# Adaptive conv stack and routed FFN on eight cores: flat step lists per engine, split setup transfers, modulation weights sent once

### Which function is being tuned?

```python
def layer(x, style, w, b, mw, mb, typ):           # four of them: same, upsample, same, downsample
    s = style @ mw.T + mb                          # 64 channel scales for each batch
    weight = SCALE * w * s[:, None, :, None]
    demod = rsqrt(sum(weight ** 2, axis=(2, 3)) + EPS)
    return conv_or_blurred_conv(x, weight * demod, typ) + b

def ffn(x):                                        # x: rows of 1024
    logits = x @ gate_w.T + expert_bias            # 4 experts
    one_hot = eye(4)[argmax(logits)]
    base = x @ W_up.T                              # 1024 x 1024
    z = einsum('nh,erh->ner', x, lora_A)           # rank 8
    d = einsum('ner,ehr->neh', z, lora_B)
    return base + einsum('neh,ne->nh', d, one_hot)

out = x + ffn(layer(layer(layer(layer(x)))))       # x: 64 x 64 x 1024
```

### What does the change do?

The four modulation matrices are sent with 64 output columns each (before, the same 64 were sent twice to fill 128 partitions), and s is made by two products of 64 output rows for each layer, one onto each half of the partitions: eight products for four. `setup` and `tables` are cut into six transfers with a semaphore each (modulation inputs, first-conv tables, conv weights, q tables, edge inputs, v tables), with pair 0's x between them as one transfer for each of its two batches, and the zero half of the edge inputs is no longer sent. Setup steps of ScalarE, VectorE and TensorE become named functions, their waits move into them, and all three engines run a flat list of steps in place of the code for pair 0 and the loop over pairs. The arithmetic of a step is not changed. In the lists, steps are put in another order: `first_h(0)` stands ahead of `demod`; the splits of the h, q and r tables, `scale_t(1, .)` and parts of the FFN weights stand earlier; `make_q(2)`, `conv_h(2, 0)` and `make_r(2)` stand inside the FFN of pair 0; and the FFN of pairs 1 and 2 is done region 0, region 2, region 1.

The core of the diff (in the VectorE list from `q_table_lo` on, the removed lines of the hunk are not shown, and unmarked lines are steps of the new list):

```diff
-        mod = sb("mod", [P, SETUP])
+        mod = sb("mod", [P, MOD_W + L * C])
         condT, mod_b, conv_b = mod[:, 0:B], mod[:, MOD_B:CONV_B], mod[:, CONV_B:E_BIAS]
-        ebias, modwT = mod[:, E_BIAS:MOD_W], mod[:, MOD_W:CONV_W]
-        wT = mod[:, CONV_W:H_TAB].rearrange("p (k c) -> p k c", c=C)
+        ebias, modwT = mod[:, E_BIAS:MOD_W], mod[:, MOD_W:MOD_W + L * C]
+        wT = sb("wT", [P, 3 * K, C])
         w1, w3 = wT[:, K:2 * K, :], wT[:, 2 * K:3 * K, :]
-        h_tab32 = mod[:, H_TAB:SETUP]
+        hq_tab = sb("hq_tab", [P, 4 * P])
+        h_tab32, q_tab32 = hq_tab[:, 0:2 * P], hq_tab[:, 2 * P:4 * P]
         ident = sb("ident", [P, P])
         s_all = sb("s_all", [P, L, B])
         d_all = sb("d_all", [P, L, B])
...
-            sp.dma_start(mod[:], setup).then_inc(l_setup, 16)
-            load_x(0)
-            sp.dma_start(tabs[:], tables).then_inc(l_tables, 16)
+            sp.dma_start(mod[:], mods).then_inc(l_mod, 16)
+            sp.dma_start(h_tab32, conv_tabs[:, 0:2, :].rearrange("p t o -> p (t o)")).then_inc(l_h_tab, 16)
+            sp.dma_start(x_cols(0, 0), x_pairs[0, :, 0, :]).then_inc(x0_landed[0], 16)
+            sp.dma_start(wT[:], conv_in).then_inc(l_conv_in, 16)
+            sp.dma_start(x_cols(0, 1), x_pairs[0, :, 1, :]).then_inc(x0_landed[1], 16)
+            sp.dma_start(q_tab32, conv_tabs[:, 2:4, :].rearrange("p t o -> p (t o)")).then_inc(l_q_tab, 16)
+            sp.dma_start(edge_in[:], conv_edge).then_inc(l_edge, 16)
+            sp.dma_start(v_tab[:], conv_tabs[:, 4:7, :]).then_inc(l_v_tab, 16)
...
+            first_h_table(0)
+            h_table_hi()
+            first_h_table(1)
+            square_w()
+            seed_v1()
+            copy_sums()
+            seed_v3()
+            fill_r_table(0)
+            root()
+            seed_v1n()
+            fill_t_table()
+            first_t()
+            fill_r_table(1)
+            scale_t(1, 0)
+            first_q()
             h_from_psum(0, 0)
-            act.wait_ge(q0_psum, 1)
-            nc.scalar.activation(Q0[:, 0, :], qr_cols(0, 0), ACT.Copy, scale=col(E2, 0, 0)).then_inc(q0_ready[0], 1)
-            act.wait_ge(h_col_ready, 1)
+            q_table_hi()
             h_columns(0, 0)
+            ffn_hi(0, 0)
+            r_from_psum(0, 0)
             h_from_psum(0, 1)
+            scale_t(1, 1)
+            fill_y_table()
+            ffn_hi(0, 1)
             h_columns(0, 1)
...
+            scale_s0()
+            square_s()
+            h_table_lo()
+            scale_s23()
+            square_w()
+            sum_w()
+            blur_v1()
+            variances()
+            blur_v3()
+            invert_root()
+            scales_e3()
+            first_t()
+            scales_e1_e2()
+            blur_v1n()
+            edge_h_scale()
+            edge_biases()
+            first_q()
             r_odd_from_psum(0, 0)
-            v_scaled = edge_v_scale()
-            edge_v_bias(v_scaled)
+            edge_u()
+            scale_t(1, 0)
+            edge_v()
...
+            q_table_lo()
             r_odd_from_psum(0, 1)
+            ffn_lo(0, 0)
+            edge_y()
+            ffn_lo(0, 2)
+            ffn_lo(0, 4)
+            r_table_lo()
+            q_split(1, 0)
             split_x(1, 0)
+            q_split(1, 1)
+            ffn_lo(0, 6)
+            ffn_lo(1, 0)
             split_x(1, 1)
+            ffn_lo(1, 2)
+            scale_t(2, 0)
             yt_out(0, 0)
+            scale_t(2, 1)
+            ffn_lo(1, 4)
             yt_out(0, 1)
+            r_odd_from_psum(1, 0)
+            h_differences(1, 0)
+            r_odd_from_psum(1, 1)
+            r_sums(1, 0)
+            h_split(1, 0)
+            r_sums(1, 1)
+            ffn_lo(1, 6)
+            r_split(1, 0)
+            h_differences(1, 1)
+            r_split(1, 1)
+            split_x(2, 0)
+            lora_lo()
+            y_from_psum(1, 0)
+            q_split(2, 0)
+            route(0)
+            q_split(2, 1)
+            h_split(1, 1)
+            ffn_lo(2, 0)
+            yt_out(1, 0)
+            r_odd_from_psum(2, 0)
+            ffn_lo(2, 2)
+            ffn_lo(2, 4)
+            scale_t(3, 0)
+            ffn_lo(2, 6)
+            y_from_psum(1, 1)
+            add(0, 0)
+            h_differences(2, 0)
+            split_x(2, 1)
+            scale_t(3, 1)
+            r_odd_from_psum(2, 1)
+            r_sums(2, 0)
+            yt_out(1, 1)
+            add(0, 1)
+            add(0, 2)
...
-            pe.wait_ge(ident_ready, 1)
-            keep_busy(5)
-            pe.wait_ge(l_setup, 16)
-            for i in range(L):
-                mm = pe.matmul(sP[:, B * i:B * i + B], modwT[:, P * i:P * i + P], condT, start=True, stop=True)
-            mm.then_inc(s_psum, 1)
+            def modulate():
+                pe.wait_ge(ident_ready, 1)
+                keep_busy(5)
+                pe.wait_ge(l_mod, 16)
+                for i in range(L):
+                    for e in range(2):
+                        mm = pe.matmul(sP[C * e:C * e + C, B * i:B * i + B], modwT[:, C * i:C * i + C], condT, start=True, stop=True,
+                                       skip_group_check=True)
+                mm.then_inc(s_psum, 1)
 
             def demod():
                 pe.wait_ge(s_ready, 1)
...
-                pe.wait_ge(x_landed[0], 16)
+                pe.wait_ge(x0_landed[a], 16)
...
-                pe.wait_ge(r_even, 2 * i)
-                pe.wait_ge(r_odd, 2 * i)
+                pe.wait_ge(r_even, 2 * i if i > 1 else upto(0, 0))
+                pe.wait_ge(r_odd, 2 * i if i > 1 else upto(0, 0))
...
+            modulate()
             keep_busy(2)
+            first_h(0)
             demod()
-            first_h(0)
+            first_h(1)
             edge_h()
-            first_h(1)
             first_q(0)
             first_q(1)
             first_r(0)
             edge_u()
             first_r(1)
+            edge_v()
             first_y(0, 0)
-            edge_v()
+            edge_y()
+            make_q(1)
             first_y(0, 1)
-            edge_y()
             first_y(1, 0)
             turn_y(0, 0)
+            conv_h(1, 0)
             first_y(1, 1)
-            conv_h(1, 0)
-            make_q(1)
             conv_h(1, 1)
             turn_y(0, 1)
-            for i in range(1, PAIRS):
-                j = i - 1
-                if j:
-                    make_q(i)
-                    conv_h(i, 0)
-                    conv_h(i, 1)
-                ffn(j, 0, 0, FP).then_inc(z_psum, 1)
-                make_r(i)
-                ffn(j, 1, 0, FP)
-                conv_y(i, 0)
-                ffn(j, 2, 0, FP // 3)
-                turn_y(i, 0)
-                conv_y(i, 1)
-                turn_z(j)
-                ffn(j, 2, FP // 3, FP // 2 + 2)
-                turn_y(i, 1)
-                ffn(j, 2, FP // 2 + 2, FP // 3 * 2)
-                if j == 0:
-                    pe.wait_ge(bt_ready, 1)
-                pe.wait_ge(zt_ready, j + 1)
-                low_rank(j, 0)
-                low_rank(j, 1)
-                ffn(j, 2, FP // 3 * 2, FP)
-                low_rank(j, 2)
-            j = PAIRS - 1
-            ffn(j, 0, 0, FP).then_inc(z_psum, 1)
-            ffn(j, 1, 0, FP)
-            turn_z(j)
-            ffn(j, 2, 0, FP // 2 + 1)
-            pe.wait_ge(zt_ready, j + 1)
-            low_rank(j, 0)
-            low_rank(j, 1)
-            ffn(j, 2, FP // 2 + 1, FP)
-            low_rank(j, 2)
+            make_r(1)
+            ffn(0, 0, 0, 6)
+            ffn(0, 0, 6, 12)
+            ffn(0, 0, 12, 18)
+            ffn(0, 0, 18, 24)
+            ffn(0, 1, 0, 6)
+            make_q(2)
+            ffn(0, 1, 6, 12)
+            ffn(0, 1, 12, 18)
+            conv_y(1, 0)
+            ffn(0, 1, 18, 24)
+            turn_y(1, 0)
+            conv_h(2, 0)
+            make_r(2)
+            conv_y(1, 1)
+            turn_z(0)
+            ffn(0, 2, 0, 6)
+            low_rank(0, 0)
+            low_rank(0, 1)
+            ffn(0, 2, 6, 8)
+            ffn(0, 2, 8, 12)
+            ffn(0, 2, 12, 14)
+            ffn(0, 2, 14, 16)
+            ffn(0, 2, 16, 18)
+            turn_y(1, 1)
+            ffn(0, 2, 18, 24)
+            low_rank(0, 2)
+            conv_h(2, 1)
+            make_q(3)
+            ffn(1, 0, 0, 12)
+            ffn(1, 2, 0, 8)
+            ffn(1, 0, 12, 24)
+            conv_y(2, 0)
+            ffn(1, 2, 8, 12)
+            ffn(1, 2, 12, 14)
+            ffn(1, 2, 14, 16)
+            turn_y(2, 0)
...
-    mod_cols = np.concatenate([mod_w, mod_w], axis=1).transpose(2, 0, 1).reshape(D, L * 2 * C)
+    mod_cols = mod_w.transpose(2, 0, 1).reshape(D, L * C)
```

More of the change, by code:

```diff
@@ L24, in adaln_ffn_kernel @@
     x_pairs: bass.AP,
-    setup: bass.AP,
-    tables: bass.AP,
+    mods: bass.AP,
+    conv_in: bass.AP,
+    conv_tabs: bass.AP,
+    conv_edge: bass.AP,
     ffn_w0: bass.AP,
@@ L188, in adaln_ffn_kernel @@
```

(237 more changed lines are left out.)

306 lines of the change are left out of this document (112 added, 194 removed).

### What did one profiled run look like?

How to read it: one execution, slowest core, us unless ns; L and a number is a source line. 1 busy time by engine, 2 the same in 40 slices (tenths; PEclk the granted TensorE clock), 3 DMA queues, 4 the chain that set the end, 5 groups by cost and what they waited for, 6 DMA issues and landing times.

```text
span 126.5 us, 1927 instructions; the slowest of 8 cores (123.3 to 126.5 us)
## 1 busy us (share of the span) xinstructions
PE 112.1 (89%) x707; PEld 105.9 (84%) x707; DVE 75.8 (60%) x180; ACT 62.0 (49%) x112; POOL 4.9 (4%) x26
## 2 busy tenths in 40 slices
PE   5288999799995996766799999999999999999990
PEld 5187778689894995756799998999999899999990
DVE  3046442526986897999964568978363875534021
ACT  4025914892499589944416557461573724200000
POOL 5001000000500000000000000000000000000000
DMA  3899898100076406200007100000620000036003
GB/s 69 230 292 276 321 360 301 43 5 0 0 243 143 156 5 239 93 0 0 0 25 240 73 0 0 0 0 5 245 87 0 0 3 5 0 133 198 5 35 131
DMA packets 3145, 12.52 MB, mean 99 GB/s; under 512 B 352, under 2 KB 480, under 8 KB 3136
## 3 DMA queue, kind: packets, MB, share of 16 engines
q1 hardware_dynamic: 3136, 12.40, 30.5%
HBM read 10.30 MB, written 2.10 MB: 98 GB/s over the span
## 4 chain that ended last, share of the span: by engine, by line
PE 67%; DVE 13%; ACT 11%; DMA 5%; issue 2%; ACTq 0%
PE f2B L1039 12%; PE f1B L1039 10%; PE f0B L1039 8%; DMA mod<-setup 5%; DVE WT L646 5%; PE yB L1012 5%; ACT WT L459 4%; PE yB L957 3%; PE h1B L929 3%; PE h0B L929 3%; PE qrB L998 3%; PE h0B L973 2%; PE h1B L973 2%; PE tB L1025 2%; PE qrB L986 2%
## 5 line engine op out<-in xcount | busy, mean ns | idle before, releaser
L1039 PE MATMUL f2B<-WT,YT 128*128 128x384 f32 x96 | 19.6, 343 | 0.0
L1039 PE MATMUL f1B<-WT,YT 128*128 128x384 f32 x96 | 17.3, 336 | 0.0
L1039 PEld LDWEIGHTS f1B<-WT,YT 128*128 128x128 f32 x96 | 16.5, 188 | 0.0
L1039 PEld LDWEIGHTS f2B<-WT,YT 128*128 128x128 f32 x96 | 16.4, 189 | 0.1
L1039 PE MATMUL f0B<-WT,YT 128*128 128x292 f32 x96 | 13.6, 298 | 1.4 <-DVE YT L641 1.4
L1039 PEld LDWEIGHTS f0B<-WT,YT 128*128 128x128 f32 x96 | 13.0, 188 | 1.7 <-DVE YT L641 1.7
L449 ACT ACTIVATE YT<-tB 128x512 fp32r<-128x512 f32 x8 | 4.8, 597 | 10.2 <-PE tB L1025 8.4
L1012 PE MATMUL yB<-G,RR 128*128 128x256 f32 x72 | 9.6, 282 | 0.0
L1012 PEld LDWEIGHTS yB<-G,RR 128*128 128x128 f32 x72 | 9.0, 189 | 0.0
L454 ACT ACTIVATE zT<-tB 96x128 fp32r<-96x128 f32 x4 | 1.1, 273 | 13.3 <-PE tB L1045 13.3
L646 DVE TENSOR_TENSOR WT<-stage,WT 128x584 fp32r<-128x584 f32 (+1 forms) x8 | 6.6, 855 | 0.4 <-ACT WT L459 0.4
(11 more groups left out here) (170 smaller groups left out, 208.8 us busy)
## 6 DMA issues: line engine op xcount, KB each, us to landing
X<-x_pairs SPq DMA_DIRECT2D x4, 513.0 KB, 6.6
rows<-x SPq DMA_DIRECT2D x4, 512.0 KB, 4.5
rows<-ffn_w SPq DMA_DIRECT2D x2, 768.0 KB, 15.0
stage<-ffn_w SPq DMA_DIRECT2D x2, 768.0 KB, 10.7
out<-rows SPq DMA_DIRECT2D x3, 512.0 KB, 2.9
stage<-ffn_w SPq DMA_DIRECT2D x2, 584.0 KB, 11.5
mod<-setup SPq DMA_DIRECT2D x1, 682.0 KB, 6.0
tabs<-tables SPq DMA_DIRECT2D x1, 656.0 KB, 9.5
```

The source lines that it names most:

```text
L1039: mm = pe.matmul(fB[r][:, 0:n], YT[:, j % 2, w, c, :], WT[:, m, c, n0:n0 + n], start=(k == 0), stop=(k == FP - 1))
```

### How fast was the old version?

| | |
|---|---|
| time, median of 3 | 127.77 us (127.43 to 128.31) |
| the profiled execution's own time | 128.25 us |
| its span (slowest of 8 cores; the cores have 123.3 to 126.5 us) | 126.5 us |
| TensorE matmul busy | 112.1 us (89%) |
| VectorE busy | 75.8 us (60%) |
| ScalarE busy | 62.0 us (49%) |
| chain that ended last | TensorE 67%, VectorE 13%, ScalarE 11%, DMA 5%, issue 2% |
| longest waits of TensorE | 2.7 us for `setup`, 1.8 for RR, 1.7 and 1.4 for YT, 1.5 for ident, 1.1 for Y |
| granted clock of this core | 1.000 |
| transfers | `setup` 682 KB, `tables` 656 KB, 12.52 MB in all |

### What happened to the run time?

Change in run time: -8.5%.

The changed kernel takes 117.06 us (median; 116.80 to 117.69) against 128.04 us for the kernel before: the ratio is 0.9153, 95% interval 0.9096 to 0.9210, so 11 us or 8.5% are gone.

The account below looks back on a forecast made before the run. The prediction took TensorE to bound the kernel from 60.8 to 123.5 us, so time could come only from ahead of it. It summed 127.77 - 3 - 3.5 + 0.5, about 121.8 us, range 118.8 to 125.3 us.

Parts of the forecast that it names:

- the head: From the start through the first convolution and demodulation: smaller transfers bring s and that convolution sooner, giving about 3 us.
- the middle: 31.0 to 60.8 us, where splits of tables and FFN weights hold TensorE up: 3.5 of its 6.1 idle us go.
- the moved splits: Some 4 us of VectorE's table and FFN weight splits move from 31.0 to 60.8 us into slack before 31 us.
- the interleaved convolutions of pair 2: Between 31.0 and 60.8 us, TensorE takes them where it would wait for weights; no separate size given.
- the 49.45 us that TensorE works ahead of 60.8 us: TensorE's work before its full stretch, 49.45 us in 60.8 us; no saving in that work was forecast.
- Two links: Before the first convolution: eight narrower products for s take about 1.9 us; x, 7.7 us before, comes sooner.
- The steady stretch: From 60.8 to 123.5 us, TensorE has nothing to win and loses, say, 0.5 us to new in-order waits.
- The path to a slower kernel: In the stretch without idle time, six waits for ScalarE and VectorE operands, 1.5 us each, cost 9 us: 130.3 us.

### Why was the prediction wrong?

**What it came to.** The main cause of the outcome is that TensorE's idle time, 11.4 us before its last product ends, fell to 3.1 us; the other 2.7 us are work that it does faster at the head. With the change put on from the front, one stage at a time, TensorE's idle and busy us on one core of each kernel are:

| kernel | idle to 31.0 us | idle 31.0 to 60.8 | idle after | busy |
|---|---|---|---|---|
| before | 5.25 | 6.10 | 0.04 | 112.1 |
| new transfers, modulation and head of the lists | 3.81 | 6.08 | 0.04 | 109.6 |
| and the new order up to the first FFN product | 3.11 | 3.61 | 0.05 | 109.2 |
| and through the FFN of the first pair | 2.37 | 0.94 | 0.03 | 109.2 |
| all | 2.47 | 0.15 | 0.50 | 109.4 |

The span of the slowest core, as the median of each kernel's executions, goes 126.4, 122.8, 119.1, 115.7 and 115.3 us: three stages give nearly equal parts.

**The step that failed: the sizes of the middle and of the head.** Of the middle the prediction said "Of its 6.1 idle us here I expect 3.5 to go." That put the moved splits and the interleaved convolutions of pair 2 into one term and kept 2.6 us of idle time without naming a wait that would keep it. 5.95 us went. This alone does not explain the miss: with 6.0 for 3.5 the prediction's sum gives 119.3 us, which is inside its range. The head was put at 3 us and is worth 5.4 up to 31 us: 2.8 us of idle time and 2.7 us of TensorE's work. The prediction took the 49.45 us that TensorE works ahead of 60.8 us as fixed; that was a term put at nothing without a reason. With both sizes put right the sum is 127.77 - 5.4 - 6.0 + 0.5, about 116.9 us, for a measured 117.06.

**The middle: two gains for one.** The prediction said that some 4 us of VectorE's splits would move from a stretch where it is busy for 90% into the first 31 us, where it was busy for 12. They did: with the new order kept up to the first FFN product, VectorE did 19.18 us in the first 30 us instead of 14.97. That took 2.5 us out of TensorE's idle time in the middle, and 0.7 us out of the time ahead of it. The interleaving is a gain of its own: with the new order up to the first FFN product and the loop's order from there on, TensorE still waited 1.7 us for the transposed z and 1.4 us ahead of the first FFN product, and the kernel took 120.65 to 121.07 us; with the interleaved FFN of pair 0 as well, it took 117.54 us, and 2.7 us more of the middle's idle time were gone. In that order `make_r(1)` runs ahead of the first FFN product, and `make_q(2)`, `conv_h(2, 0)` and `make_r(2)` run where TensorE had waited. The later order took the last 0.8 us.

**The head: the path was right, the size too low.** The prediction had a smaller first transfer, s earlier, and the first convolution near 7 us. It starts at 6.74 for 11.04 us on the slowest cores. With both the transfers and the modulation undone under the new lists the kernel took 119.81 us for 117.06, so they are worth 2.75 us; with the modulation alone undone it took 117.96, 0.9 us of that. The order is worth about 1.2 us: from the first product for s to the first convolution it takes 4.1 us in the kernel before and 2.9 on five of eight cores with the new order and the old transfers (the others wait for x). Two links were off. s takes 0.98 us by eight products of 64 rows, where the prediction kept 1.9 us; and once s is early, the first convolution of the slowest core waits for x (6.64 us) and not for its table (5.98 us), so the bytes that lie ahead of x in the queue count.

**The steady stretch: right.** The prediction took off 0.5 us for new in-order waits. TensorE is busy for 52.07 of the last 52.60 us, and after 60.8 us it is idle for 0.5 us on each of the eight cores, where it was 0.03 to 0.04. With the old loop order kept in this stretch the idle time is 0.03 us, but 0.8 us more are idle in the middle, and the kernel took 117.54 us for 117.06: the order costs what was said where it stands and gives a little more ahead of it, though the difference of the two times is within their scatter. The 0.5 us was a guess of the prediction, and its size is luck. The path to a slower kernel, six new waits of 1.5 us, did not come about: no wait of TensorE in this stretch is over 0.2 us.

**What the prediction did not see: TensorE's pace at the head.** The same plain f32 record of 256 columns (each product has two) takes 634 ns early and 378 ns later, at a granted clock that the profile gives as 1.00 in both. In the kernel before, the slowest core gets to the short products only at about 19 us; in the changed kernel the short products begin at about 12 us. So the second convolution takes 2.50 for 3.62 us and the edge products 0.82 for 1.50; with 0.91 us less for s these are the 2.7 us by which TensorE's busy time fell. The durations are those of its two levels, 1.2 and 2.4 GHz: eight records of the long kind take 3.60 us and eight of the short kind 1.78 us. The Trainium skill says in "TensorE: Matmul & The Clock Gate" (Part 1) that the array runs at the lower level by default and that sustained activity releases the upper one; the traces agree, by these two durations.

That the idle time ahead has a part in it is shown in the kernel before: there TensorE waits 1.3 to 2.7 us for the first transfer, where the changed kernel has at most 0.2 us. Dummy products in this gap, and nothing else, brought short products for the second convolution to seven of eight cores (three before), made the mean span of the cores some 1.7 us shorter and the kernel 1.0 us faster (ratio 0.9922, 0.9889 to 0.9954). The length of the gap does not settle it, though: in the kernel before, two of the three cores with the short products had waited 2.4 us, and two of those with the long ones 1.3 and 1.5 us. How much of the head's gain is pace brought forward by the missing gap was not separated in the changed kernel.

### What carries over to other kernels?

When two engines hold each other up in a stretch, count the idle time of the one that bounds the rest, and ask of every wait what would keep it once independent work stands in front of it; without such a wait, expect it all to go. An in-order engine with a full list behind a wait is idle by the order of its list and not by lack of work: here filling one pair's FFN with the next pair's convolutions took out 2.7 us, as much as moving 4.2 us of VectorE's work ahead did (2.5). In a head that waits for data, count the bytes that stand ahead of each tile in the queue, and ask what TensorE does until then: idle time there can be paid again in slow products. And do not take TensorE's busy time as fixed; here it fell by 2.7 us although the arithmetic is the same.

### What was not expected of the hardware?

- Eight products of 64 rows, alternating between the two partition halves, take 0.98 us where four of 128 rows take 1.89 us, both ahead of the short products. The Trainium skill ("TensorEngine Tiling (Array Packing)", Key Properties) says that different tiles can load weights and multiply in parallel; that would fit, but no run here separates it from cheaper loads of narrower weights.
- The cores of one execution differ by when TensorE's short products begin. In the kernel before, the three cores whose second convolution is short throughout have spans of 123.3 to 124.3 us, and the five where it is not 125.1 to 126.5 us. One of its other executions had all eight cores at 124.2 us or less and took 126.12 us. In the changed kernel all eight lie within 1.8 us.
- The granted clock in the profile does not show the slow products at the start: it reads 1.00 while a record of 256 columns takes 634 ns. Once the short products have been reached it does. With the gap filled in the kernel before, one core made s in 1.07 us, waited 0.9 us, and then ran from 9 to 19 us at a granted clock of 0.50, again with records of 634 ns; its mean granted clock is 0.956 and its span 125.8 us, beside 120.8 us for a core of the same execution that kept the short products. One or two cores with such a mean (0.955, 125.2 to 125.7 us) were in each of four other executions of that kernel. Why one core falls back and another does not, after the same wait, is open.
